# Attention loops written out in line, one load of the expert number a tile, and identity transposes in two waits of TensorE

### What is the reference?

```python
def attention(q_in, kv, Wq, Wk, Wv, Wo):          # 16 heads of 128, softmax over 1024 keys
    q = (q_in @ Wq).reshape(b, sq, H, HD) * HD ** -0.5
    k = (kv @ Wk).reshape(b, skv, H, HD)
    v = (kv @ Wv).reshape(b, skv, H, HD)
    attn = softmax(einsum('bqhd,bkhd->bhqk', q, k))
    return einsum('bhqk,bkhd->bqhd', attn, v).reshape(b, sq, H * HD) @ Wo

def ffn(hs):                                      # top 2 of 8 experts, each 512 -> 2 x 256 -> 512
    probs = softmax(hs @ router_gate.T)
    scores, idx = top_k(probs, 2); scores /= scores.sum(-1)
    # for each chosen (token, expert): (up * silu(gate)) @ down[expert] * score, added to the token's row

x = x + tanh(g_xattn) * attention(layernorm(x), ctx)
x = x + tanh(g_ffn) * ffn(layernorm(x))
```

### What does the change do?

The loops over groups and batches of the attention become Python loops, so that all 64 slots stand in line on every engine, with constants in the waits. In the expert tiles TensorE loads the number of a tile's expert once, between the products of the tile before it, and uses it for both of the tile's product groups. TensorE transposes the identity 16 times into the output bank at the start of the attention, and 46 times into a transposition bank at the end of the routing stage; nobody reads these results.

```diff
--- before.py
+++ after.py
@@ -230,12 +230,11 @@
                     slot(n + j, (LOOKBACK + j) % GROUP, batch, prep if j == last else None,
                          prep if j == last - 1 else None)
 
-            with eng.Fori(0, B - 1) as b:
-                with eng.Fori(0, GROUPS - 1) as g:
+            for b in range(B):
+                for g in range(GROUPS - 1):
                     group(LOOKBACK + H * b + GROUP * g, b, None)
-                group(LOOKBACK + H * b + GROUP * (GROUPS - 1), b, b + 1)
-            with eng.Fori(0, GROUPS - 1) as g:
-                group(LOOKBACK + H * (B - 1) + GROUP * g, B - 1, None)
+                if b < B - 1:
+                    group(LOOKBACK + H * b + GROUP * (GROUPS - 1), b, b + 1)
             for j in range(GROUP):
                 n = N - LOOKBACK + j
                 slot(n, n % GROUP, B - 1, None, None)
@@ -287,7 +286,7 @@
 
             def load_batch(b):
 
-                if not isinstance(b, int):
+                if b:
 
                     sp.wait_ge(fill_done, FILLS * b)
                 sp.dma_start(ctx_raw[:], ctx_v[b, 0]).then_inc(ctx_loaded, 16)
@@ -305,7 +304,7 @@
 
                     sp.wait_ge(out_bank_free, 1 + QT * H * (stored + 1))
                     sp.dma_start(x2_v[stored], acc[:]).then_inc(acc_moved, 16)
-                    if not isinstance(stored, int):
+                    if stored < B - 1:
 
                         sp.wait_ge(acc_moved, 16 * (2 * stored + 2))
                         sp.dma_start(acc[:], x_v[stored + 1]).then_inc(acc_moved, 16)
@@ -331,12 +330,11 @@
                         load_batch(prep)
                     slot(n + j, (LOOKBACK + j) % GROUP, batch if prep is not None and j == GROUP - 1 else None)
 
-            with sp.Fori(0, B - 1) as b:
-                with sp.Fori(0, GROUPS - 1) as g:
+            for b in range(B):
+                for g in range(GROUPS - 1):
                     group(LOOKBACK + H * b + GROUP * g, b, None)
-                group(LOOKBACK + H * b + GROUP * (GROUPS - 1), b, b + 1)
-            with sp.Fori(0, GROUPS - 1) as g:
-                group(LOOKBACK + H * (B - 1) + GROUP * g, B - 1, None)
+                if b < B - 1:
+                    group(LOOKBACK + H * b + GROUP * (GROUPS - 1), b, b + 1)
             for j in range(GROUP):
                 slot(N - LOOKBACK + j, (N - LOOKBACK + j) % GROUP, B - 1 if j == GROUP - 1 else None)
             sp.wait_ge(acc_moved, 16 * 2 * B)
@@ -552,6 +550,8 @@
         @block.tensor
         def _(pe):
             pe.wait_ge(ident_ready, 1)
+            for _ in range(16):
+                pe.transpose(ps_out[:, 0:P], ident[:], ident[:])
 
             def wait_for_bank(n, prep, step):
 
@@ -1099,6 +1099,9 @@
                 pe.wait_ge(marks_ready, 2 * (i + 1))
                 pe.matmul(ps_tokens[:], in_row[:, i % MARKS], in_tile[:, i % MARKS], start=i == 0,
                           stop=i == CHOICES * TT - 1).then_inc(marks_used, 1)
+            pe.wait_ge(hT_ready, TT + 1)
+            for _ in range(46):
+                pe.transpose(ps_hT[1][:, 0:P], ident[:], ident[:])
 
 
 def expert_tiles(nc, h_rows, sums, out, ident, slot_token, slot_sum, tile_expert, tile_edge, weights):
@@ -1286,8 +1289,10 @@
                     ins = pe.transpose(ps_hT[parity][:, k * P:(k + 1) * P], h[:, parity, k * P:(k + 1) * P], ident[:])
                 ins.then_inc(hT_done, 1)
 
-            def expert_of(j):
-                return pe.value_load(tile_expert[0:1, j:j + 1], min_val=0, max_val=E - 1)
+            expert = {}
+
+            def load_expert(j):
+                expert[j] = pe.value_load(tile_expert[0:1, j:j + 1], min_val=0, max_val=E - 1)
 
             def actT_of(j, parity):
                 pe.wait_ge(act_ready, j + 1)
@@ -1296,7 +1301,7 @@
                 ins.then_inc(aT_done, 1)
 
             def down_of(j, parity):
-                e = expert_of(j)
+                e = expert[j]
                 pe.wait_ge(aT_low, j + 1)
                 if inside(j, 2, TILES):
 
@@ -1311,9 +1316,11 @@
                     hT_of(0, 0)
                 if inside(j, 1, TILES):
                     actT_of(j - 1, 1 - parity)
-                e = expert_of(j)
+                e = expert[j]
                 pe.wait_ge(hT_low, j + 1)
                 for k in range(KT):
+                    if k == 2 and j + 1 < TILES:
+                        load_expert(j + 1)
                     ins = products(pe, ps_gu[parity][:].rearrange("p f o -> p (f o)"), [a[:, k * P:(k + 1) * P] for a in hT],
                                    [w[:, e, k] for w in weights], k == 0, k == KT - 1)
                 ins.then_inc(gu_done, 1)
@@ -1322,6 +1329,7 @@
                 if inside(j, 1, TILES):
                     down_of(j - 1, 1 - parity)
 
+            load_expert(0)
             over_tiles(pe, step)
             actT_of(TILES - 1, (TILES - 1) % 2)
             down_of(TILES - 1, (TILES - 1) % 2)
```

### What does the profiler show before the change?

How to read it: one execution, slowest core, us unless ns; L and a number is a source line. 1 busy time by engine, 2 the same in 40 slices (tenths; PEclk the granted TensorE clock), 3 DMA queues, 4 the chain that set the end, 5 groups by cost and what they waited for, 6 DMA issues and landing times. The chain is left out here.

```text
span 2271.1 us, 33935 instructions
## 1 busy us (share of the span) xinstructions
PE 2102.5 (93%) x10638; PEld 1765.8 (78%) x10638; DVE 1454.0 (64%) x2123; ACT 1098.5 (48%) x1992; POOL 784.0 (35%) x542
## 2 busy tenths in 40 slices
PE   6999999989999999898999999999999994749995
PEld 5888888877888888787888887788888882637774
DVE  4667676766676666775776667666666673673332
ACT  3555555554555555554555555555555542423332
POOL 1333333323333333332333333333333322154452
PEclk9999999999999999999999999999999996559998
DMA  3444444554444444445444446364444433734556
GB/s 124 108 112 115 112 111 111 148 126 127 103 116 114 111 119 115 134 118 127 112 111 111 111 115 162 94 153 109 119 117 113 111 84 102 236 103 87 102 104 139
DMA packets 174984, 269.56 MB, mean 119 GB/s; under 512 B 24984, under 2 KB 106904, under 8 KB 174816
## 3 DMA queue, kind: packets, MB, share of 16 engines
q1 hardware_dynamic: 162880, 239.24, 41.7%
q0 software_dynamic: 9888, 24.81, 5.7%
q10 hardware_dynamic: 2112, 4.19, 0.6%
HBM read 115.26 MB, written 22.87 MB: 61 GB/s over the span
## 5 line engine op out<-in xcount | busy, mean ns | idle before, releaser
L354 POOL TENSOR_TENSOR pT_lo<-moved,pT_hi 128x512 fp32r<-128x512 f32 x256 | 331.9, 1306 | 717.2 <-ACT pT_hi L386 661.5
L415 ACT ACTIVATE probs<-ps_scores,neg_max 128x1024 f32<-128x1024 f32 x256 | 285.5, 1116 | 164.3 <-DVE neg_max L491 134.7
L491 DVE TENSOR_REDUCE neg_max<-ps_scores 128x1 f32<-128x1024 f32 x256 | 313.0, 1223 | 37.9 <-PE ps_scores L23 27.2
L498 DVE STREAM_TRANSPOSE blocks<-probs 128x1024 f32<-128x1024 f32 x256 | 315.8, 1234 | 0.0
L386 ACT ACTIVATE pT_hi<-moved 128x512 fp32r<-128x512 f32 x512 | 281.9, 625 | 54.6 <-DMA moved<-blocks 50.2
L21 PE MATMUL ps_proj<-wvp_hi,ctxT_hi 128*128 128x256 f32 x1024 | 290.7, 284 | 5.4 <-DVE kT_lo L469 3.5
L23 PE MATMUL ps_proj<-wvp_hi,ctxT_lo 128*128 128x256 f32 x1024 | 290.5, 284 | 0.0
L22 PE MATMUL ps_proj<-wvp_lo,ctxT_hi 128*128 128x256 f32 x1024 | 290.3, 283 | 0.0
L386 ACT ACTIVATE kT_hi<-ps_proj 128x512 fp32r<-128x512 f32 x128 | 76.5, 598 | 299.7 <-PE ps_proj L23 299.7
L469 DVE TENSOR_TENSOR v_lo<-ps_proj,v_hi 128x256 fp32r<-128x256 f32 x256 | 105.8, 413 | 175.6 <-ACT v_hi L386 175.1
L21 PE MATMUL ps_scores<-kT_hi,qT_hi 128*128 128x512 f32 x512 | 203.1, 397 | 16.3 <-issue 11.0
(11 more groups left out here) (180 smaller groups left out, 4266.3 us busy)
## 6 DMA issues: line engine op xcount, KB each, us to landing
moved<-blocks SPq DMA_DIRECT2D x1024, 128.0 KB, 2.4
wqk_raw<-in_L_xattn_Wq_dram SPq DMA_DIRECT2D x64, 256.0 KB, 3.0
wqk_raw<-in_L_xattn_Wk_dram SPq DMA_DIRECT2D x64, 256.0 KB, 3.3
wv_raw<-in_L_xattn_Wv_dram SPq DMA_DIRECT2D x32, 512.0 KB, 4.8
wo_raw<-in_L_xattn_Wo_dram SPq DMA_DIRECT2D x64, 256.0 KB, 2.6
w_raw<-_ffn_expert_gate_up_dram SPq DMA_DIRECT2D x32, 256.0 KB, 3.7
ctx_raw<-in_ctx_dram SPq DMA_DIRECT2D x4, 1024.0 KB, 5.5
xn<-in_x_dram SPq DMA_DIRECT2D x4, 1024.0 KB, 7.9
```

The lines of the kernel that those rows point to most:

```text
L354: nc.gpsimd.tensor_tensor(out, whole, high.bitcast(F32), ALU.subtract).then_inc(ready, 1)
L415: nc.scalar.activation(probs[:, i % 2], ps_scores[i % 2][:], ACT.Exp, bias=neg_max[:, ring, i:i + 1], accum_out=row_sum[:, ring, i:i + 1]) ...
L491: nc.vector.tensor_reduce(neg_max[:, ring, i:i + 1], ps_scores[i % 2][:], AX_X, ALU.max, negate=True).then_inc(max_ready, 1)
L498: nc.vector.transpose(blocks[:, :, i].rearrange("p c k j -> p k c j"), probs[:, i % 2].rearrange("p (k c j) -> p k c j", c=NB, j=BLK)).the ...
```

### What were the times without the change?

| what | value |
|---|---|
| time, median of three runs | 2267.01 us |
| the profiled execution: time, span | 2272.85 us, 2271.1 us |
| TensorE matmul busy | 2102.5 us, 93% of the span |
| VectorE, ScalarE, GpSimd busy | 64%, 48%, 35% |
| TensorE busy from 500 to 1000 us | 487.13 of 500 us, granted clock 0.99 |
| granted clock 2000 to 2040, 2040 to 2060, 2060 to 2080 us | 0.50, 0.85, 1.00 |
| instructions moved by the two instruction queues | 56 packets, 0.92 MB and 48 packets, 0.39 MB |

### Faster or slower?

New time over old: 0.9912, so faster.

The changed kernel takes 2249.92 us (median of 6 runs, 2247.04 to 2254.42); the kernel before, run beside it, took 2271.11 us (6 runs). The ratio is 0.9912, 95% interval 0.9890 to 0.9934: about 20 us less. The profiled execution has a span of 2248.3 us against 2271.1 us, 22.8 us less.

A forecast was written before the change was run, and what follows sets the result against it. With TensorE busy for 93% of the span, straight code could win only time in which TensorE stands still. The terms -11 - 4 - 3 - 4 + 3 - 2 = -21 us on 2267.0 gave 2246 us, range 2228 to 2264.

The forecast's parts named there:

- the jumps: In the attention, the outer batch loop's two jumps back stop TensorE and VectorE; code in line removes them: minus 11 us.
- times without instructions: At the attention's two stops, 11.0 us in sum, engines reach the outer loop's start again without their instructions.
- Refilling after each stop: In the attention, refilling the pipeline after each of two stops costs some 2 us more, an estimate: minus 4 us.
- Small gaps from waits on registers: Waits on constants instead of registers may close small gaps that no profile row shows: minus 3 us allowed.
- The expert number loaded once: In the expert tiles, one load a tile instead of two takes most of TensorE's 3.4 + 1.6 us stops: minus 4 us.
- The 46 transposes: At the routing stage's end they last about 7 us, so the stage's end waits for TensorE: plus 3 us.
- The first tile at the full clock: In the expert tiles, the first tile running at the full clock gives back about 2 us.
- The 16 transposes at the start: At the attention's start they fill a wait that a transfer ends: 0 us.

### Why was the prediction right, and which steps of it were not?

**The main cause.** The time fell from 2271.1 us to 2249.9 us mainly because the outer loop over the batches no longer jumps back. At each of its two jumps TensorE and VectorE stopped for about 5 us with nothing to wait for, 11.0 us in sum on either engine. With the outer loop alone in line the kernel took 2258.2 us beside 2272.5 us, a ratio of 0.9929 where the whole change has 0.9912; with only the inner loops in line both stops stayed (11.1 us), and the ratio was 0.9987. The second cause, about 5 us, is the single load of the expert number. The forecast named the jumps as its largest term, 11 us. A slot is the work on one head of one batch, from one first operation of VectorE to the next; the two slots at the jumps indeed became 11.2 us shorter.

**What the stops are.** The forecast took them for times without instructions. The trace supports it but does not prove it: it shows nothing that either engine waits for there, and it shows a burst of instruction transfers, six and seven in the 8 us around the two stops, two at the same place with the outer loop in line, and none from 190 to 310 us in the short inner loop. It does not show which engine a transfer serves, nor the engines' store of instructions. The data transfers were dense at the first stop (a DMA share of 1.02), and whether the jump is as dear when they are not, no run shows. The Trainium skill, page "Runtime: NRT & Kernel Launch", section "Instruction fetch mechanics", says that instructions are fetched ahead in sequence only, and that a taken branch to a target outside the small window held must be fetched first. The traces agree: a slot with a far jump is 5.4 and 5.9 us longer, one with the near jump of a four-slot loop 0.17 us. For a compare-and-branch the Trainium skill, page "Advanced Engine Details and Errata", section "Control Flow Timing", gives about 108 ns. The 0.17 us of the near jump are of that order; they can hold other work of the loop as well, and no run separates it.

**Refilling after each stop, forecast 4 us in all.** The two slots behind the jumps became 3.2 us shorter between the traces of the two kernels. Over all eight traces they take 60.4 to 61.1 us in sum with the jumps and 57.3 to 59.0 us without, 2.6 us less on average, so the term was somewhat too large. The mechanism is partly another: after a stop of 4.6 us TensorE's products started every 0.43 us instead of every 0.23 us for 4 us, at a granted clock of 0.50, so the lower clock level was part of the price.

**Small gaps from waits on registers, forecast 3 us: this step failed.** A slot without a stop takes 27.83 us with waits on registers and with waits on constants, so there are no gaps of this kind in it. On the whole time a small gain is left open: with only the inner loops in line the ratio was 0.9987, with an interval from 0.9974 to 1.0000. What filled the term's place in the sum are three slots that prepare a new batch, 4.9 us shorter between these two traces. They took 128.8 to 133.9 us in sum over eight traces, 133.8 and 133.9 us with both loops kept, 133.1 and 132.9 us with one of them in line and 128.8 to 132.0 us with both in line, so only part of the 4.9 us can be owed to the change. Some of it is the pace of TensorE: one group of four transposes of such a slot took 1.12 us before and 0.66 us after. But it took 0.66 us also in the two other traces that keep the outer loop, so this part looks like chance. The cause of the rest stays open.

**The expert number loaded once, forecast 4 us.** Two loads made TensorE stop in the tiles by itself, 5.0 us in the waits listed. On the kernel before, this change alone measured a ratio of 0.9975, and tiles 5.2 us shorter; in the changed kernel's trace they are 7.1 us shorter. The term was a little too small: it took most of the visible stops, and all of them went.

**The 46 transposes, forecast to cost 3 us.** They did: TensorE held up the end of the routing block, and the first gather of the tiles' rows came 3.3 us later, counted from VectorE's last step. Without the 46 the kernel took 2246.4 us, with 92 of them 2255.4 us.

**The first tile at the full clock, forecast to give back 2 us: this step failed.** It gave nothing back. The transposes did raise the clock, but while TensorE waited 4.4 us for the gathered rows it fell again. Windows of the trace after (the columns behind the engines' busy times are the granted clock, the DMA share and GB/s):

```profile
2016.00:2020.00 4.00, 4.00 (x33) 3.90 (x31) 0.53 (x4) 0.00 (x0) 0.00 (x0) 0.87 0.00 0
2020.00:2024.00 4.00, 0.14 (x2) 0.00 (x0) 0.00 (x0) 0.00 (x0) 2.02 (x2) 0.98 0.23 67
2024.00:2028.00 4.00, 2.00 (x6) 1.52 (x7) 0.85 (x2) 1.88 (x2) 0.00 (x0) 0.50 0.24 67
```

The mean clock is 0.98 from 2020 to 2024 us, in the pause, and 0.50, the 1.2 GHz level, when the first tile begins at 2024.5 us. The first expert product took 0.79 us with 0, 46 and 92 transposes ahead of it. Work that lasts until the data is there might keep the clock up, which no run tried; here it would sit ahead of the block's end, which the gather itself waits for.

**The 16 transposes at the start, forecast 0.** Right by the traces: VectorE's first operation of the first slot starts at 97.9 to 99.1 us with them and at 96.8 to 99.2 us without, over three and five traces. In two of three traces the first eight transposes of real data ran in 1.09 us instead of 1.94 us, but the next ones start at about 14 us in every trace, behind ScalarE's and VectorE's copies. No timed comparison has them alone.

**The sum.** Forecast 21 us less, measured 20 to 21 us. That it came out so closely is in part luck: two misses, 3 us of small gaps that no slot shows and 2 us of clock that did not come back, were offset by the preparing slots, 4.9 us, which the forecast did not name, and by tiles that shortened more than forecast.

### What carries over to other kernels?

Look for stops without a cause that fall on several engines at once at the start of a loop pass: here they pointed to a far jump back, and it was enough to write out that loop; the short inner loop could stay. See whether instruction transfers come in a burst there. The short loop with waits on registers cost an undisturbed slot nothing. Work that is only to keep the clock up must not sit ahead of something that the awaited data itself depends on: 46 transposes cost 3.3 us there and gave nothing back.

### What did the runs show of the hardware?

- A far jump stopped TensorE and VectorE for 4.6 to 6.4 us, with a body of 8 slots (four in the inner loop, four behind it) or of 16 slots in line; a jump over four slots made its slot 0.17 us longer, and the next one took that back.
- Instructions came in six and seven transfers within 8 us around the two far jumps, and in none over 120 us in the short loop.
- In a pause of 4.4 us TensorE's granted clock went from 1.00 to 0.50, after 46 transposes as after 92.
- The straight code moved 1.43 + 0.46 MB of instructions instead of 0.92 + 0.39 MB, and from 30 to 1900 us no engine shows a stop of 5 us without a cause.
